# A mixture-of-experts stage with eight weight buffers, eight gather buffers, and gathers that leave the pad slots out

## The chip, the cores and the metric

The kernel runs on one core of a Trainium2 chip, as one program. The metric is the device time of one execution in microseconds. Three runs of the kernel before took 1096.12, 1101.08 and 1098.8 us; their median is 1098.8 us.

## The reference, cut to what matters

The reference is a two-layer decoder on 8 sequences of 128 tokens with 256 features (1024 tokens in all). Six stages, A to F, follow each other, each with a residual sum and a layer norm: self attention (A), cross attention (B), a mixture of 64 experts (C), linear attention (D), a cross attention with windows (E), and a mixture of 8 experts with a shared one (F). The change lies in stage C:

```
logits = x @ gate_weight.T                       # 1024 tokens, 64 experts
routing_weights, selected_experts = top_k(softmax(logits), 8)
routing_weights /= routing_weights.sum(-1)
for every expert e:                              # dense form of the reference
    gate, up = split(x @ wgu[e])                 # 256 -> 2 x 96
    final += combine[:, e] * ((silu(gate) * up) @ wd[e])   # 96 -> 256
x = layernorm(x + final)
```

Each token needs 8 of the 64 experts, so 8192 pairs of token and expert are computed.

## The kernel before, in words

Everything up to the routing is done in dense tiles of 128 tokens. Stage C is sparse. The 8192 pairs are sorted by expert into slots, and each expert's slots are filled up with pads to a multiple of 128. A tile is 128 slots of one expert. The program is written for the worst case, `NT = TOP0 * T // P + E0 - 1` = 127 tiles, so it always runs 127 tiles with 16256 slots, of which 8192 hold a pair; the other 8064 are pads, some within a tile, some in tiles that are all pads. Tables built on VectorE (`dve_tables`) say which expert a tile has (`eidx`), which token a slot has (`tidx`), and in which 8 slots a token's results lie (`sidx`). In `tidx` a pad is 0, so a pad's gather fetches token 0.

Each tile goes through these steps, and each is a stream of its own engine with semaphores between them:

- SyncE (`sp_sparse`): `tile_weights` loads the tile's expert weights from HBM (128 rows of 640 floats, 320 KB) into one of `NW` = 4 buffers `wraw`. It first reads the expert's number into a register (`value_load`), and then waits until `down` of the tile that had the buffer four tiles earlier is done (`S_down`). `tile_rows` stores a finished tile of results (128 rows of 256 floats, 128 KB) to `slot_rows` in HBM.
- GpSimd (`pool_sparse`): `tile_tokens` issues an indirect DMA that gathers 128 rows of `token_rows` (256 features and 64 routing weights each, 160 KB a tile) into one of `NX` = 4 buffers `xg`.
- TensorE: `x_T` (two transposes), `gate_up` (waits for the weights' semaphore `m_w` first), `h_T` and `down`. Step s of its loop runs `x_T(s + 1)`, `gate_up(s)`, `h_T(s - 1)`, `down(s - 2)` in that order.
- ScalarE: `x_copy`, `gate` (SiLU), and `y_copy` into one of `NX` = 4 buffers `yst`; `y_copy(i)` waits until the store of tile i - 4 has landed.
- VectorE: `slot_weights` picks the routing weight of each slot, `hidden` multiplies, `h_copy` copies.

SyncE's loop over the tiles sets the order of the loads and stores on its one queue:

```
for i in range(NW):
    tile_weights(i)
for i in range(NT):
    if i + NW < NT:
        tile_weights(i + NW)
    tile_rows(i)
    if i == 8:
        for M in ("D", "E"):
            for t, src in loads[M]:
                sp.dma_start(t[...], src).then_inc(S(f"{M}_loaded"), 16)
```

At i = 8 it thus also issues the 21 loads of stages D and E. When the last store has landed, GpSimd gathers each token's 8 results back from `slot_rows` (`token_slots`, 64 gathers of 128 rows) into `fin`, which lies in the scratch `held1`, VectorE sums them (`expert_sums`), and stage D begins. The scratches `held0`, `held1` and `held2` share their memory with the buffers `shared` of later stages.

Of the kernel before, what the change touches and what calls it, by code (L numbers as in the profile page):

```python
# [38 lines left out]
XC = D + E0  # L39
NX = 4  # L40
ROUND = 12582912.0
# [7 lines left out]
def build(nc, a, out):  # L49

    ctx = ExitStack()
    with ctx:
# [166 lines left out]
        def hold(n, width):  # L219
            nonlocal at_  # L220
            out = [held[:, at_ + u * width:at_ + (u + 1) * width] for u in range(n)]
            at_ += n * width
            assert at_ <= held.shape[1]
            return out

        xg, yst = hold(NX, XC), hold(NX, D)
        xT2, sg2, h2, hT2 = hold(2, D), hold(2, I0), hold(2, I0), hold(2, P)
        picked, wcol = hold(2, E0), hold(1, NX)[0]
# [15 lines left out]
        SUMS = {"counts": 1, "slots": 2, "ends": 3, "experts": 4}  # L244
        USED = [16 * len(range(k, NT, NX)) for k in range(NX)]
        token_rows = nc.dram_tensor("token_rows", [T, XC], F32).ap()
# [34 lines left out]
        def loaded(eng, layer):  # L281

            eng.wait_ge(S(f"{layer}_loaded"), 16 * len(loads[layer]))

        def settle(eng):
# [93 lines left out]
        def sp_sparse(sp):  # L379

            rows = token_rows.rearrange("(b p) n -> p b n", p=P)
            cm = ROUTE["B"]["cm"].rearrange("p (b n) -> p b n", n=E0)
            for h in range(2):
                four = slice(4 * h, 4 * h + 4)
                sp.wait_ge(S("xn"), nb("B", 4 * h + 4))
                settle(sp)
                sp.dma_start(rows[:, four, 0:D], X[:, four, :]).then_inc(S("S_rows"), 16)
                sp.wait_ge(S("B_cm"), h + 1)
                settle(sp)
                sp.dma_start(rows[:, four, D:XC], cm[:, four, :]).then_inc(S("S_rows"), 16)  # L390
            sp.wait_ge(S("S_tables"), TABLE["experts"])
            settle(sp)

            def tile_weights(i):

                expert = sp.value_load(eidx[0:1, i:i + 1], min_val=0, max_val=E0 - 1)
                if i >= NW:
                    sp.wait_ge(S("S_down"), i - NW + 1)
                    settle(sp)
                sp.dma_start(wraw[i % NW][:, 0:CW], a["C_w"][bass.ds(expert, 1)].rearrange("o p n -> p (o n)"))\  # L400
                  .then_inc(S(f"m_w{i % NW}"), 16)

            def tile_rows(i):

                sp.wait_ge(S("S_y"), i + 1)
                settle(sp)
                sp.dma_start(slot_rows[i * P:(i + 1) * P, :], yst[i % NX]).then_inc(S(f"m_t{i % NX}"), 16)

            for i in range(NW):
                tile_weights(i)  # L410
            for i in range(NT):
                if i + NW < NT:
                    tile_weights(i + NW)
                tile_rows(i)
                if i == 8:
                    for M in ("D", "E"):
                        for t, src in loads[M]:
                            sp.dma_start(t[tuple(slice(None) for _ in t.shape)], src).then_inc(S(f"{M}_loaded"), 16)
# [728 lines left out]
        def pe_sparse(pe):  # L1147
# [40 lines left out]
            def gate_up(i):  # L1188

                pe.wait_ge(S(f"m_w{i % NW}"), 16 * (i // NW + 1))  # L1190
                pe.wait_ge(S("S_xt"), i + 1)
                if i >= 2:
                    pe.wait_ge(S("S_h"), i - 1)
                for c in range(C):
                    mm = pe.matmul(ps[:, 2 + i % 2, 0:2 * I0], xT2[i % 2][:, c * P:(c + 1) * P],  # L1195
                                   wraw[i % NW][:, c * 2 * I0:(c + 1) * 2 * I0], start=(c == 0), stop=(c == C - 1))
                mm.then_inc(S("S_gu"), 1)
# [8 lines left out]
            def down(i):  # L1206

                pe.wait_ge(S("S_ht"), i + 1)
                if i >= 2:
                    pe.wait_ge(S("S_y"), i - 1)  # L1210
                pe.matmul(ps[:, 6 + i % 2, 0:D], hT2[i % 2][0:I0, :], wraw[i % NW][0:I0, C * 2 * I0:CW], start=True,  # L1211
                          stop=True).then_inc(S("S_down"), 1)
# [410 lines left out]
        def act_sparse(act):  # L1623
# [15 lines left out]
            def y_copy(i):  # L1639

                act.wait_ge(S("S_down"), i + 1)
                if i >= NX:
                    act.wait_ge(S(f"m_t{i % NX}"), 16 * (i // NX))
                act.activation(yst[i % NX], ps[:, 6 + i % 2, 0:D], ACT.Copy).then_inc(S("S_y"), 1)  # L1644

# [180 lines left out]
        def dve_tables(dve, choose):  # L1826
# [41 lines left out]
            dve.wait_ge(S("S_sums"), SUMS["experts"] + B)  # L1868
            dve.tensor_copy(tidx[:, :], ps[:, 5, 0:P]).then_inc(S("S_tables"), 1)

# [36 lines left out]
        def expert_sums(dve, b):  # L1907
# [6 lines left out]
            t = fin[b % 2]  # L1914
            dve.wait_ge(S(f"S_x{b % 2}"), USED[b % 2] + 16 * TOP0 * (b // 2 + 1))
            then(dve.tensor_tensor(t[:, 0:4 * D], t[:, 0:4 * D], t[:, 4 * D:8 * D], ALU.add), 1)
# [305 lines left out]
        def dve_moe(dve, L):  # L2222

            def step(x, k, t, j):
# [5 lines left out]
                if k < 2:  # L2230
                    dve.wait_ge(S("m_spread"), (1, 3, 2, 4)[2 * k + t])
                    if t == 0 and not first(j):
                        dve.wait_ge(S(f"m_t{k}"), (j * 16 + USED[k]))
                elif t == 0:
                    dve.wait_ge(S(f"m_t{k}"), (j * 16 + 16 + USED[k]))
                dve.tensor_tensor(a2[t], a1[t], wbc[k][:, t * HALF:(t + 1) * HALF], ALU.mult)\  # L2236
# [152 lines left out]
        def pool_split(pool, L, x, u, k, j):  # L2389

            pool.wait_ge(S(f"m_w{k}"), (j * 16 + 16 + USED[k]))
            settle(pool)
# [36 lines left out]
        def pool_sparse(pool):  # L2429

            def tile_tokens(i):

                if i >= NX:
                    pool.wait_ge(S("S_xtr"), i - NX + 1)
                    pool.wait_ge(S("S_wsel"), i - NX + 1)
                    settle(pool)
                pool.indirect_dma_start(xg[i % NX], None, token_rows, bass.IndirectOffsetOnAxis(tidx[:, i:i + 1], 0))\  # L2437
                    .then_inc(S(f"S_x{i % NX}"), 16)

            def token_slots(b):  # L2440
# [4 lines left out]
                for k in range(TOP0):  # L2445
# [10 lines left out]
            for k in range(NX):  # L2456
                pool.wait_ge(S(f"S_x{k}"), USED[k])
            pool_biases(pool)
            for k in range(NX):
                pool.wait_ge(S(f"m_t{k}"), USED[k])  # L2460
            settle(pool)
            for b in range(5):
                token_slots(b)
            pool.wait_ge(S("S_x0"), USED[0] + 16 * TOP0 * 3)
            pool_roots(pool, "C", 0)
            for b in range(5, B):
                token_slots(b)
            pool.wait_ge(S("S_x1"), USED[1] + 16 * TOP0 * 4)
            pool_roots(pool, "C", 1)
# [11 lines left out]
def constants():  # L2481
# [147 lines left out]
```

## Time and profile before

| | us |
|---|---|
| median of three runs | 1098.8 |
| the profiled execution's own time | 1097.69 |
| its span in the profile | 1095.9 |
| TensorE busy (matmul) in the span | 829.9 |
| GpSimd busy | 324.4 |
| first gather of a tile issued, at | 218.96 |
| first gather of the results issued, at | 613.27 |

The two last lines, read from the span's start, bound the stage of the expert tiles: 394.3 us. The page shows it in slices 9 to 22 of 40 (27.4 us each), where the DMA engines move 173 to 255 GB/s and TensorE is busy two to seven tenths. A time in the rows is counted from the span's start; the execution's own time is 1.8 us longer than the span.

### The profile page before, as it was taken

Reading aid. Unit: us, or ns where it says so; the run is one execution under the profiler, and the core shown is the slowest. Engines: PE = TensorE matmul, PEld = TensorE weight load, DVE = VectorE, ACT = ScalarE, POOL = GpSimd, SP = SyncE. Lnnn points to the kernel's source line nnn. Section 1 sums busy time; section 2 is a strip of 40 time slices with the busy share of each in tenths; the row PEclk is TensorE's granted clock in tenths of the full one; section 3 lists DMA queues with packets and bytes.
Section 4 is the critical chain, followed back from the end, with each engine's and each line's share of the span. In section 5 each row is a group of like instructions: output and inputs, shape, how many; then the busy total and the mean of one; then the engine's idle time right before and its main releaser. Section 6 shows DMA issues by size and latency. Waiting matters only on the chain. (4 is left out here: it accounts for less than half of the span.)

```text
span 1095.9 us, 19301 instructions
## 1 busy us (share of the span) xinstructions
PE 829.9 (76%) x5734; PEld 633.4 (58%) x5734; DVE 544.7 (50%) x1870; ACT 435.0 (40%) x1033; POOL 324.4 (30%) x505
## 2 busy tenths in 40 slices
PE   6999997662665565766655805689999998999994
PEld 5788884351544454544444402356778786688883
DVE  3776786921222222222223124767888884555555
ACT  4778772031333233333222102123477775432231
POOL 1121222041233333233223476632100103344340
PEclk9999998887899999899888956889999999999997
DMA  6000000169688878788777332201111112375501
GB/s 222 2 2 2 2 21 30 49 175 255 188 226 221 228 214 223 209 230 223 188 182 173 110 105 77 68 6 27 41 31 38 34 25 74 62 166 120 112 20 39
DMA packets 73033, 121.05 MB, mean 110 GB/s; under 512 B 15337, under 2 KB 43797, under 8 KB 72798
## 3 DMA queue, kind: packets, MB, share of 16 engines
q1 hardware_dynamic: 63482, 90.46, 29.8%
q0 software_dynamic: 9456, 29.44, 11.4%
q8 instruction: 45, 0.74, 0.3%
q14 instruction: 50, 0.41, 0.1%
HBM read 95.51 MB, written 19.57 MB: 105 GB/s over the span
## 5 line engine op out<-in xcount | busy, mean ns | idle before, releaser
L1195 PE MATMUL ps<-wraw,held 128*128 128x192 f32 x508 | 127.1, 377 | 153.8 <-DMA wraw<-in_C_w 153.7
L2437 POOL DMA_INDIRECT held<-token_rows,f x127 | 120.3, 948 | 294.0 <-DVE held L1878 172.5
L1195 PEld LDWEIGHTS ps<-wraw,held 128*128 128x128 f32 x508 | 88.7, 209 | 181.7 <-DMA wraw<-in_C_w 181.5
L1895 DVE COPY held<-ps 96x128 f32<-96x128 f32 x127 | 36.5, 288 | 290.0 <-PE ps L1204 290.0
L1637 ACT ACTIVATE held<-ps 128x96 f32<-128x96 f32 x127 | 31.9, 251 | 222.4 <-PE ps L1195 222.4
L1142 PE MATMUL ps<-shared 128*128 128x512 f32 x408 | 100.3, 395 | 0.0
L2297 POOL TENSOR_SCALAR newton<-agg 128x1 f32<-128x1 f32 x32 | 7.1, 223 | 290.5 <-DVE agg L1710 290.4
L1142 PEld LDWEIGHTS ps<-shared 128*128 128x128 f32 x408 | 77.1, 190 | 17.8 <-issue 1.5
L1211 PE MATMUL ps<-wraw,held 96*128 96x256 f32 x254 | 82.9, 410 | 0.0
L2447 POOL DMA_INDIRECT held<-slot_rows,sidx x64 | 62.7, 979 | 33.5 <-issue 18.8
L1644 ACT ACTIVATE held<-ps 128x256 f32<-128x256 f32 x127 | 48.8, 384 | 45.0 <-PE ps L1211 45.0
L1630 ACT ACTIVATE held<-ps 128x256 f32<-128x256 f32 x127 | 48.1, 378 | 38.8 <-PE ps L1185 38.1
L2034 DVE CUSTOM_DVE_ANT_0 ps<-ps,c_smask_bf 128x256 f32<-128x256 f32 x128 | 52.0, 448 | 15.2 <-PE ps L933 15.2
L510 PE MATMUL ps<-c_ident_bf 128*128 128x512 bf16 x207 | 53.8, 401 | 2.1 <-DVE mcol L2028 1.0
L1185 PE MATMUL ps<-c_ident,held 128*128 128x128 f32 x254 | 52.6, 291 | 2.8 <-DMA held<-token_rows,f 2.8
L1672 ACT ACTIVATE shared<-pT 128x512 fp32r<-128x512 f32 x34 | 21.5, 633 | 73.1 <-DVE pT L2236 73.1
L1185 PEld LDWEIGHTS ps<-c_ident,held 128*128 128x128 f32 x254 | 38.6, 153 | 19.1 <-DMA held<-token_rows,f 3.5
L1726 DVE TENSOR_REDUCE mx<-ps 128x8 f32<-128x1024 f32 x32 | 39.0, 1220 | 21.2 <-PE ps L584 21.2
L2399 POOL CAST shared<-wraw 128x512 fp32r<-128x512 f32 (+1 forms) x34 | 23.8, 700 | 76.5 <-PE ps L1246 72.6
L1211 PEld LDWEIGHTS ps<-wraw,held 96*128 96x128 f32 x254 | 41.8, 207 | 5.9 <-DVE held L1895 0.3
L1246 PE MATMUL ps<-shared 128*128 128x512 f32 x136 | 42.4, 393 | 0.2 <-DVE al L2239 0.2
L2239 DVE TENSOR_TENSOR al<-pT,shared 128x512 fp32r<-128x512 f32 x34 | 30.4, 893 | 23.8 <-ACT shared L1672 23.8
(278 smaller groups left out, 1952.2 us busy)
## 6 DMA issues: line engine op xcount, KB each, us to landing
wraw<-in_C_w SPq DMA_DIRECT2D x127, 320.0 KB, 3.7
slot_rows<-held SPq DMA_DIRECT2D x127, 128.0 KB
kbd<-combine_F SPq DMA_DIRECT2D x15, 512.0 KB
wraw<-in_F_w SPq DMA_DIRECT2D x17, 384.0 KB, 6.9
kbd<-kbd SPq DMA_DIRECT2D x96, 32.0 KB, 1.9
held<-token_rows,f POOLq DMA_INDIRECT x127, 4.7
kT<-kbd SPq DMA_DIRECT2D x48, 32.0 KB, 1.8
c_ctx_t<-in_ctx_t SPq DMA_DIRECT2D x1, 1024.0 KB, 8.5
```

The lines of the kernel that those rows point to most:

```text
L510: pe.matmul(ps[:, bank, :], ident16[:, :], bc(ident16[:, :], 1, 4), start=True, stop=True, skip_group_check=True)
L1142: mm = pe.matmul(GU[t][s], w[u][:, (c * 2 + s) * P:(c * 2 + s + 1) * P], xx[:, c, t * HALF:(t + 1) * HALF], start=(i == 0), stop=(i == 5))
L1185: mm = pe.transpose(ps[:, i % 2, c * P:(c + 1) * P], xg[i % NX][:, c * P:(c + 1) * P], ident[:, :])
L1195: mm = pe.matmul(ps[:, 2 + i % 2, 0:2 * I0], xT2[i % 2][:, c * P:(c + 1) * P], wraw[i % NW][:, c * 2 * I0:(c + 1) * 2 * I0], start=(c == 0 ...
L1211: pe.matmul(ps[:, 6 + i % 2, 0:D], hT2[i % 2][0:I0, :], wraw[i % NW][0:I0, C * 2 * I0:CW], start=True, stop=True).then_inc(S("S_down"), 1)
L1246: mm = pe.matmul(Y[:, 2 * m + t, :], w[u][:, (4 + m) * P:(5 + m) * P], x_[t][:, :], start=(first(x) and i == 0), stop=False, skip_group_ch ...
L1630: act.activation(xT2[i % 2], ps[:, i % 2, 0:D], ACT.Copy).then_inc(S("S_xt"), 1)
L1644: act.activation(yst[i % NX], ps[:, 6 + i % 2, 0:D], ACT.Copy).then_inc(S("S_y"), 1)
L1726: dve.reduce_max(mx[u][:, :], s3, AX.X).then_inc(S("mx"), 1)
L2034: top_ = dve.tensor_tensor_reduce(s_, s_, smask[1][:, :], 1.0, float(LOWEST), ALU.add, ALU.max, accum_out=m4[:, g0 + k % 3 - 1, 1, o:o + 1])
L2437: pool.indirect_dma_start(xg[i % NX], None, token_rows, bass.IndirectOffsetOnAxis(tidx[:, i:i + 1], 0))\
L2447: pool.indirect_dma_start(fin[b % 2][:, k * D:(k + 1) * D], None, slot_rows, bass.IndirectOffsetOnAxis(sidx[:, col:col + 1], 0))\
```

## The change

It has three parts.

1. Weights: eight buffers (`NC` = 8) in place of four. Four are `wraw`, four more lie in `held1`; these take the semaphores of the finished loads A0 to A3 and count on from their values. SyncE loads eight tiles ahead: eight loads stand before its loop, and `tile_weights(i + 8)` ahead of `tile_rows(i)`.
2. Gathers: eight buffers `xg` (`NX` = 8). The results' buffers `yst` stay four (`NY` = 4). To make room in `held0`, `xT2`, `sg2` and `h2` move to `e[1]`, `hT2` to `f[1]`.
3. Pads: the constant `S_token` is lowered by T = 1024 and `tidx` gets 1024 added back, so a slot with a token has the same index as before and a pad has 1024. The gather has `bounds_check=T - 1, oob_is_err=False`: an index over 1023 is left out, and the buffer keeps what it held. So that it holds numbers from the start, GpSimd sets the eight buffers to zero once, ahead of the first gather.

The order of the instructions on SyncE, at the last loads ahead of the loop and the loop's first turn. Before (wraw0 to wraw3 are the four weight buffers, held0 has the results):

```order
L400 DMA wraw3<-in_C_w 128x640
L396 TENSOR_LOAD f0
L396 ISA x2
L400 ISA [waits S_down]
L400 DMA wraw0<-in_C_w 128x640
L407 DMA slot_rows<-held0 128x256 [waits S_y]
```

After (held1 has the four further buffers):

```order
L417 DMA held1<-in_C_w 128x640
L413 TENSOR_LOAD f0
L413 ISA x2
L417 ISA [waits S_down]
L417 DMA wraw0<-in_C_w 128x640
L424 DMA slot_rows<-held0 128x256 [waits S_y]
```

The turn itself is the same: a register load, a wait for `down`, a weight load, a wait for the results, a store. The weight load that stands in it is for four tiles later than it was.

GpSimd, from the end of stage B to the gathers of the results. Before:

```order
L2302 TENSOR_TENSOR rstd<-newton 128x1 [waits newton]
L2437 DMA held<-token_rows,f 128x320 [waits S_rows,S_tables]
L2437 DMA held<-token_rows,f 128x320 x3
L2437 DMA held<-token_rows,f 128x320 [waits S_xtr,S_wsel] x123
L2377 CAST shared<-arena 96x1408 [waits S_x3,S_x2,D_loaded,S_x1,S_x0]
```

After:

```order
L2319 TENSOR_TENSOR rstd<-newton 128x1 [waits newton]
L2471 MEMSET held 128x2560 [waits sub]
L2454 DMA held<-token_rows,f 128x320 [waits S_tables,S_zero,S_rows]
L2454 DMA held<-token_rows,f 128x320 x7
L2454 DMA held<-token_rows,f 128x320 [waits S_xtr,S_wsel] x119
L2394 CAST shared<-arena 96x1408 [waits S_x5,S_x4,S_x6,S_x3,S_x7,S_x2,D_loaded,S_x1,S_x0]
```

The memset stands ahead of the first gather; eight gathers, not four, are issued without a wait on a tile.

The diff, cut to its core:

```diff
-NX = 4
+NX = 8
+NY = 4
+NC = 8
...
-        xg, yst = hold(NX, XC), hold(NX, D)
-        xT2, sg2, h2, hT2 = hold(2, D), hold(2, I0), hold(2, I0), hold(2, P)
+        xg, yst = hold(NX, XC), hold(NY, D)
+        xT2, sg2, h2 = ([e[1][:, at_ + u * w:at_ + (u + 1) * w] for u in range(2)]
+                        for at_, w in ((0, D), (2 * D, I0), (2 * D + 2 * I0, I0)))
+        hT2 = [f[1][:, u * P:(u + 1) * P] for u in range(2)]
+        cw = [w[:, 0:CW] for w in wraw] + [held1[:, u * CW:(u + 1) * CW] for u in range(NC - NW)]
...
+        def weights_sem(i):
+
+            k = i % NC
+            return S(f"m_w{k}") if k < NW else S(f"A{k - NW}_loaded")
+
+        def weights_before(i):
+
+            k = i % NC
+            return 0 if k < NW else 16 * len(loads[f"A{k - NW}"])
...
-                if i >= NW:
-                    sp.wait_ge(S("S_down"), i - NW + 1)
+                if i >= NC:
+                    sp.wait_ge(S("S_down"), i - NC + 1)
                     settle(sp)
-                sp.dma_start(wraw[i % NW][:, 0:CW], a["C_w"][bass.ds(expert, 1)].rearrange("o p n -> p (o n)"))\
-                  .then_inc(S(f"m_w{i % NW}"), 16)
+                sp.dma_start(cw[i % NC], a["C_w"][bass.ds(expert, 1)].rearrange("o p n -> p (o n)"))\
+                  .then_inc(weights_sem(i), 16)
...
-            for i in range(NW):
+            for i in range(NC):
                 tile_weights(i)
             for i in range(NT):
-                if i + NW < NT:
-                    tile_weights(i + NW)
+                if i + NC < NT:
+                    tile_weights(i + NC)
                 tile_rows(i)
...
-                pe.wait_ge(S(f"m_w{i % NW}"), 16 * (i // NW + 1))
+                pe.wait_ge(weights_sem(i), 16 * (i // NC + 1) + weights_before(i))
...
-                if i >= NX:
-                    act.wait_ge(S(f"m_t{i % NX}"), 16 * (i // NX))
-                act.activation(yst[i % NX], ps[:, 6 + i % 2, 0:D], ACT.Copy).then_inc(S("S_y"), 1)
+                if i >= NY:
+                    act.wait_ge(S(f"m_t{i % NY}"), 16 * (i // NY))
+                act.activation(yst[i % NY], ps[:, 6 + i % 2, 0:D], ACT.Copy).then_inc(S("S_y"), 1)
...
-            dve.tensor_copy(tidx[:, :], ps[:, 5, 0:P]).then_inc(S("S_tables"), 1)
+            dve.tensor_scalar(tidx[:, :], ps[:, 5, 0:P], float(T), None, ALU.add).then_inc(S("S_tables"), 1)
...
-                pool.indirect_dma_start(xg[i % NX], None, token_rows, bass.IndirectOffsetOnAxis(tidx[:, i:i + 1], 0))\
+                pool.indirect_dma_start(xg[i % NX], None, token_rows, bass.IndirectOffsetOnAxis(tidx[:, i:i + 1], 0),
+                                        bounds_check=T - 1, oob_is_err=False)\
                     .then_inc(S(f"S_x{i % NX}"), 16)
...
+            pool.wait_ge(S("sub"), 4 * B)
+            settle(pool)
+            pool.memset(held[:, 0:NX * XC], 0.0).then_inc(S("S_zero"), 1)
+            pool.wait_ge(S("S_zero"), 1)
             pool.wait_ge(S("S_rows"), 64)
...
-    c["S_token"] = (token[:, None] + P * np.arange(B)[None, :]).astype(np.float32)
+    c["S_token"] = (token[:, None] + P * np.arange(B)[None, :] - T).astype(np.float32)
```

## Rows read from the trace of the kernel before

**Rows 1.** Groups by line, 300 to 500 us: count | busy, mean ns | idle before, releaser.

```profile
L1195 PE MATMUL ps<-wraw,held 128*128 128x192 f32 x284 | 68.1, 365 | 74.9 <-DMA wraw<-in_C_w 74.9
L2437 POOL DMA_INDIRECT held<-token_rows,f x71 | 67.1, 945 | 134.1 <-DVE held L1878 110.4 <-PE ps L1185 21.2 <-issue 2.5
```

**Rows 2.** Timeline, 525 to 530 us, TensorE and SyncE's queue: start, duration, engine, line.

```profile
525.59 0.34 SPq L400 DMA_DIRECT2D wraw<-in_C_w  x1
526.10 0.92 PE L1195 MATMUL ps<-wraw,held 128*128 128x192 f32 x4 [0.53 <-DMA wraw<-in_C_w]
...
529.79 0.92 PE L1195 MATMUL ps<-wraw,held 128*128 128x192 f32 x4 [2.01 <-DMA wraw<-in_C_w]
```

**Rows 3.** Timeline of SyncE's queue: the four loads ahead of the loop.

```profile
196.40 0.37 SPq L400 DMA_DIRECT2D wraw<-in_C_w  x1
...
199.78 0.34 SPq L400 DMA_DIRECT2D wraw<-in_C_w  x1
```

**Rows 4.** Timeline of SyncE's queue: the loop's first turns, and those around i = 8.

```profile
229.35 0.35 SPq L400 DMA_DIRECT2D wraw<-in_C_w  x1
...
231.06 0.56 SPq L400 DMA_DIRECT2D wraw<-in_C_w  x1
...
253.05 0.42 SPq L418 DMA_DIRECT2D arena<-in_D_wqk  x1
...
268.29 0.34 SPq L400 DMA_DIRECT2D wraw<-in_C_w  x1
268.74 0.36 SPq L407 DMA_DIRECT2D slot_rows<-held  x1
269.92 0.45 SPq L400 DMA_DIRECT2D wraw<-in_C_w  x1
```

**Rows 5.** Timeline of TensorE: two steps with no wait for weights.

```profile
227.30 0.82 PE L1195 MATMUL ps<-wraw,held 128*128 128x192 f32 x4
...
228.71 0.49 PE L1195 MATMUL ps<-wraw,held 128*128 128x192 f32 x2
```

**Rows 6.** DMA queues, 300 to 500 us: packets, MB, share of 16 engines.

```profile
q1 hardware_dynamic: 20215, 32.26, 56.2%
q0 software_dynamic: 3369, 11.48, 23.5%
```

**Rows 7.** Busy time by stretch: stretch, its length, engines, TensorE's clock, DMA share, GB/s.

```profile
15.00:20.00 5.00, 3.99 (x32) 2.92 (x28) 4.01 (x5) 2.76 (x6) 0.00 (x0) 1.00 1.00 394
260.00:262.00 2.00, 0.00 (x0) 0.00 (x0) 0.00 (x0) 0.00 (x0) 0.00 (x0) 0.80 1.09 414
300.00:350.00 50.00, 31.17 (x163) 24.20 (x162) 12.78 (x71) 16.35 (x55) 17.00 (x18) 0.98 0.81 222
500.00:530.00 30.00, 17.43 (x94) 13.41 (x93) 7.61 (x44) 9.75 (x32) 10.39 (x11) 1.00 0.86 224
```

**Rows 8.** Tile wraw: from a load's issue to its landing.

```profile
DMA to landing us min/median/max: 2.9/3.8/16.3
```

**Rows 9.** Timeline of GpSimd and SyncE's queue: both ends of the stage.

```profile
178.24 0.19 POOL L2302 TENSOR_TENSOR rstd<-newton 128x1 f32<-128x1 f32 x1
218.96 1.24 POOL L2437 DMA_INDIRECT held<-token_rows,f  x1 [40.53 <-DVE f L1869]
220.51 0.96 POOL L2437 DMA_INDIRECT held<-token_rows,f  x1 [0.30 <-issue]
221.77 0.95 POOL L2437 DMA_INDIRECT held<-token_rows,f  x1 [0.30 <-issue]
...
609.08 1.88 SPq L407 DMA_DIRECT2D slot_rows<-held  x3
...
613.27 0.99 POOL L2447 DMA_INDIRECT held<-slot_rows,sidx  x1 [10.68 <-DMA slot_rows<-held]
```

**Rows 10.** Groups by line on GpSimd, the whole span.

```profile
L2351 POOL MEMSET vE<- 128x768 f32 x3 | 2.1, 727 | 0.0
```

**Rows 11.** DMA queues, 613.3 to 660 us, where only gathers of results run.

```profile
q0 software_dynamic: 1728, 4.72, 35.9%
```

**Rows 12.** DMA queues, the whole span.

```profile
q0 software_dynamic: 9456, 29.44, 11.4%
```

More of the change, by code:

```diff
@@ L222, in hold @@
             at_ += n * width
-            assert at_ <= held.shape[1]
+            assert at_ <= held.shape[1], at_
             return out
-        xg, yst = hold(NX, XC), hold(NX, D)
-        xT2, sg2, h2, hT2 = hold(2, D), hold(2, I0), hold(2, I0), hold(2, P)
+        xg, yst = hold(NX, XC), hold(NY, D)
[3 more added lines that the diff above has]
+        cw = [w[:, 0:CW] for w in wraw] + [held1[:, u * CW:(u + 1) * CW] for u in range(NC - NW)]
         picked, wcol = hold(2, E0), hold(1, NX)[0]
@@ L244, in build @@
         SUMS = {"counts": 1, "slots": 2, "ends": 3, "experts": 4}
-        USED = [16 * len(range(k, NT, NX)) for k in range(NX)]
+        GATHERED = [16 * len(range(k, NT, NX)) for k in range(NX)]
+        STORED = [16 * len(range(k, NT, NY)) for k in range(NY)]
+        WEIGHED = [16 * len(range(k, NT, NC)) for k in range(NC)]
         token_rows = nc.dram_tensor("token_rows", [T, XC], F32).ap()
@@ L406, in tile_rows @@
                 settle(sp)
-                sp.dma_start(slot_rows[i * P:(i + 1) * P, :], yst[i % NX]).then_inc(S(f"m_t{i % NX}"), 16)
-            for i in range(NW):
+                sp.dma_start(slot_rows[i * P:(i + 1) * P, :], yst[i % NY]).then_inc(S(f"m_t{i % NY}"), 16)
+            for i in range(NC):
                 tile_weights(i)
             for i in range(NT):
-                if i + NW < NT:
-                    tile_weights(i + NW)
+                if i + NC < NT:
+                    tile_weights(i + NC)
                 tile_rows(i)
@@ L1195, in gate_up @@
                     mm = pe.matmul(ps[:, 2 + i % 2, 0:2 * I0], xT2[i % 2][:, c * P:(c + 1) * P],
-                                   wraw[i % NW][:, c * 2 * I0:(c + 1) * 2 * I0], start=(c == 0), stop=(c == C - 1))
+                                   cw[i % NC][:, c * 2 * I0:(c + 1) * 2 * I0], start=(c == 0), stop=(c == C - 1))
                 mm.then_inc(S("S_gu"), 1)
@@ L1210, in down @@
                     pe.wait_ge(S("S_y"), i - 1)
-                pe.matmul(ps[:, 6 + i % 2, 0:D], hT2[i % 2][0:I0, :], wraw[i % NW][0:I0, C * 2 * I0:CW], start=True,
+                pe.matmul(ps[:, 6 + i % 2, 0:D], hT2[i % 2][0:I0, :], cw[i % NC][0:I0, C * 2 * I0:CW], start=True,
                           stop=True).then_inc(S("S_down"), 1)
@@ L1914, in expert_sums @@
             t = fin[b % 2]
-            dve.wait_ge(S(f"S_x{b % 2}"), USED[b % 2] + 16 * TOP0 * (b // 2 + 1))
+            dve.wait_ge(S(f"S_x{b % 2}"), GATHERED[b % 2] + 16 * TOP0 * (b // 2 + 1))
             then(dve.tensor_tensor(t[:, 0:4 * D], t[:, 0:4 * D], t[:, 4 * D:8 * D], ALU.add), 1)
@@ L2232, in step @@
                     if t == 0 and not first(j):
-                        dve.wait_ge(S(f"m_t{k}"), (j * 16 + USED[k]))
+                        dve.wait_ge(S(f"m_t{k}"), (j * 16 + STORED[k]))
                 elif t == 0:
-                    dve.wait_ge(S(f"m_t{k}"), (j * 16 + 16 + USED[k]))
+                    dve.wait_ge(S(f"m_t{k}"), (j * 16 + 16 + STORED[k]))
                 dve.tensor_tensor(a2[t], a1[t], wbc[k][:, t * HALF:(t + 1) * HALF], ALU.mult)\
@@ L2389, in pool_split @@
         def pool_split(pool, L, x, u, k, j):
-            pool.wait_ge(S(f"m_w{k}"), (j * 16 + 16 + USED[k]))
+            pool.wait_ge(S(f"m_w{k}"), (j * 16 + 16 + WEIGHED[k]))
             settle(pool)
@@ L2456, in pool_sparse @@
             for k in range(NX):
-                pool.wait_ge(S(f"S_x{k}"), USED[k])
+                pool.wait_ge(S(f"S_x{k}"), GATHERED[k])
             pool_biases(pool)
-            for k in range(NX):
-                pool.wait_ge(S(f"m_t{k}"), USED[k])
+            for k in range(NY):
+                pool.wait_ge(S(f"m_t{k}"), STORED[k])
             settle(pool)
@@ L2463, in pool_sparse @@
                 token_slots(b)
-            pool.wait_ge(S("S_x0"), USED[0] + 16 * TOP0 * 3)
+            pool.wait_ge(S("S_x0"), GATHERED[0] + 16 * TOP0 * 3)
             pool_roots(pool, "C", 0)
@@ L2467, in pool_sparse @@
                 token_slots(b)
-            pool.wait_ge(S("S_x1"), USED[1] + 16 * TOP0 * 4)
+            pool.wait_ge(S("S_x1"), GATHERED[1] + 16 * TOP0 * 4)
             pool_roots(pool, "C", 1)
```

## The prediction

> **What bounds the kernel now.** I read the groups by line first, then the timeline of a few tiles, the queue of SyncE, the DMA queues and the busy time by stretch.
>
> The stage of the expert tiles runs from GpSimd's first gather at 218.96 to its first gather of results at 613.27, 394.3 us for 127 tiles, 3.10 us a tile [rows 9]. In its middle, 300 to 500 us, 71 tiles pass (284 matmuls of `gate_up`, four a tile), 2.82 us each. TensorE sits idle 74.9 us of the 200 ahead of `gate_up`, all of it for the weights' DMA [rows 1]. No other engine's wait stands there: GpSimd waits for VectorE to free a gather buffer, so the gathers are ahead of need.
>
> The wait is a matter of lead, not only of bytes. The load issued at 525.59 goes into a buffer that `down` has just freed, and its tile is two steps away: it serves the `gate_up` at 529.79, which waited 2.01 us [rows 2]. From issue to landing a load takes 3.8 us in the median and never under 2.9 [rows 8]. A step that needs no waiting takes TensorE 1.41 us (227.30 to 228.71) [rows 5], so two steps are shorter than the load. The DMA engines, meanwhile, are at a share of 0.81 and 222 GB/s, while they reach 394 GB/s in 15 to 20 us [rows 7].
>
> **The change part by part.**
>
> Eight weight buffers. The lead becomes six steps. Six steps of 1.41 us are 8.5 us, over twice the median landing of 3.8 us, so the wait as such goes. What is late next? Three candidates, each with a price per tile.
>
> SyncE's queue. A turn issues one load and one store, with a register load between. Where nothing held it back, right after the loads of D and E, load to load took 1.63 us (268.29 to 269.92); the loop's first turn took 1.71 (229.35 to 231.06) [rows 4]. The loads ahead of the loop come every 1.13 us ((199.78 - 196.40) / 3) [rows 3], and a store's own turn adds the rest. So SyncE cannot go under about 1.63 us a tile. Today that is hidden in 2.82.
>
> The Trainium skill, "DMA: Bandwidth & Descriptors", section "Latency and other measured facts", gives a floor of about 600 ns for such a register load. With the two issues of 0.34 and 0.36 us that alone would be an estimate of 1.3 us, and TensorE's 1.41 would decide; the rows have 1.63, and they decide.
>
> TensorE: 1.41 us a step [rows 5], under SyncE's 1.63. Its other partners need less: GpSimd issues a gather every 1.26 us (220.51 to 221.77) [rows 9].
>
> The DMA engines. A tile moves 320 KB of weights, 128 KB of stores and 160 KB of gathers. In 300 to 500 us the queue of SyncE holds 56.2% and that of GpSimd 23.5% of the engines [rows 6], which over 71 tiles is 1.58 and 0.66 us a tile.
>
> Pads left out. 8192 of 16256 slots hold a pair, so the gathers shrink to 0.504: 0.66 becomes 0.33 us. The sum is 1.92 us a tile, an upper bound as long as packets of the two queues don't overlap; but shares over 1 stand in the trace (1.09 at 414 GB/s in 260 to 262 us [rows 7]), so they do overlap. The lower bound is the bytes, 327.7 + 131.1 + 82.6 = 541 KB a tile, at the 394 GB/s of loads alone: 1.37 us. Gathers alone need no more: 4.72 MB at a share of 0.359 of 46.7 us [rows 11] is 281 GB/s of busy engine.
>
> The Trainium skill, "HBM Reference", section "Specifications", has about 425 GB/s for a core that streams alone and about 358 as the share of each of two. By 425 a tile's bytes would take an estimated 1.27 us, by 358 1.51, both below SyncE's turn; the 394 GB/s of the trace lies between.
>
> So a tile costs between 1.63 (SyncE, with the DMA hidden) and 1.92 us (DMA with no overlap). Loads that arrive unevenly will make both show. I take the middle, 1.775 us.
>
> Eight gather buffers. They lift no wait that ends last today [rows 1]; I cost them at nothing. They let the gathers be issued ahead when the DMA rings get fuller, and that is the cover they give.
>
> The bounds check on GpSimd. No row shows a gather with it. A plain one takes 0.945 us [rows 1] and the issue 0.30 between two [rows 9]. Leaving out half of the rows could make it cheaper, down to about half, the check dearer, up to double (1.89). Cheaper saves nothing, since 1.26 us is hidden below 1.775. I take the same 0.945. It stays hidden up to 1.775 - 0.30 = 1.48 us.
>
> Stores. `yst` stays at four buffers, and a store now goes into the queue behind up to six weight loads. `y_copy` of tile i + 4 waits for the store of tile i. If the DMA engines keep up, the loads ahead have landed and the store finds a short queue; if they don't, the engines are the bound anyway and this wait only moves TensorE's idle time. Cost nothing beyond the DMA's price.
>
> The loads of D and E. They occupy SyncE from 253.05 to the next weight load at 268.29, 15.2 us [rows 4]. With SyncE as pace maker, these 15.2 us come on top of the turns in full; the eight buffers hide them only if SyncE has slack elsewhere, which I don't assume.
>
> The memset of 128 x 2560 on GpSimd: 768 columns take 0.727 us [rows 10], so about 2.4 us. GpSimd is idle from 178.4 to 218.96 [rows 9]; it is hidden. The four loads more ahead of SyncE's loop take 4 x 1.13 = 4.5 us from 200.9 on, before the first gather: hidden. VectorE's copy of `tidx` becomes an addition of the same size: nothing.
>
> **The sum.** SyncE's loop begins as before at 229.35 [rows 4], since it waits for the first `down`. Then 119 turns with a load and a store: 119 x 1.775 = 211.2. The loads of D and E: 15.2. Eight turns with a store alone, at a little over TensorE's pace: 8 x 1.5 = 12.0. From the last store's issue to the first gather of results today: 613.27 - 610.6 = 2.7 (three stores within 609.08 to 610.96) [rows 9]. That ends the stage at 229.35 + 211.2 + 15.2 + 12.0 + 2.7 = 470.5 where it was 613.27: 142.8 us less. All behind it is unchanged and starts so much earlier. The profiled execution took 1097.69 us, 1.1 under the median; less 142.8 it is 954.9. I predict 955.
>
> **The rivals.**
>
> The DMA engines are the bound. For it: a share of 0.81 already today [rows 7], and mixed reads and writes that never ran at 394 GB/s for long. Against: today's share counts overlapped packets twice. At 1.92 us a tile: 119 x 1.92 = 228.5, stage end 487.7, time 972. If stores, gathers and loads disturb each other to 2.16 us, it is 1000.
>
> The pads are not saved: a row left out costs the engines as much as one fetched. Nothing in the trace speaks for or against. Then 1.58 + 0.66 = 2.24 us a tile, 119 x 2.24 = 266.6, time 1010, from the DMA's bound alone.
>
> The checked gather is dearer, and GpSimd becomes the bound. At double, 1.89 + 0.30 = 2.19 us, 127 gathers from 218.96 end at 497.1; with some 12 us for the last tile the stage ends near 509, time 993.
>
> On the other side: the same mechanism with a check made index by index. GpSimd's gathers then fill the stage, and slower than before begins where 127 x (g + 0.30) + 12 exceeds 394.3, at g = 2.71 us, nearly three times today's 0.945. At g = 3.2 us it is 127 x 3.5 + 12 = 456.5, 62 us more than today: 1160. Against it: the count of indices is the same 128, and each is only compared with one number.
>
> **How the numbers follow.** The forecast, SyncE and DMA near each other at 1.60 to 1.85 us: 52%, its own range 934 to 964. The DMA bound, 964 to 1000: 27%. Pads not saved or the DMA worse, 1000 to 1060: 8%. The gather at up to double, around 993: 5%. Slower than before: 4%. SyncE quicker than its rows, below 932: 4%. The range from 932 to 1000 holds the first two and about half of the fourth, some 82%. What a measurement of this kernel can tell from no change is about 0.5%, 5.5 us; only the last rival ends on the slow side, and little ends near zero: faster 0.95, same 0.01, slower 0.04.
>
> **What would show each step right or wrong.** In the changed profile TensorE's idle time ahead of `gate_up` for the weights should shrink from 75 of 200 us to under 15 in the middle of the stage. SyncE's queue should show load to load near 1.7 us with few waits; if it waits long for `down`, SyncE is not the pace maker. The DMA queue of GpSimd, 29.44 MB over the span now [rows 12], should move 8064 x 1280 B = 10.3 MB less, and the rate in the stage should rise to about 300 GB/s. Gathers of L2454 should stay near 0.95 us. A stage that still lasts over 300 us would make the prediction wrong; so would a stretch behind the stage that does not simply move forward.

## The result and the profile after

The changed kernel took 943.5 us in the median (941.76 to 949.68, four runs); the kernel before took 1097.46 us on the same chip. The ratio is 0.862, with a 95% interval of 0.855 to 0.869. The prediction was 955 us with a range of 932 to 1000.

The profiled execution, by the lines of the table of before:

| | us |
|---|---|
| the profiled execution's own time | 941.76 |
| its span | 939.9 |
| TensorE busy (matmul) | 794.2 |
| GpSimd busy | 333.5 |
| first gather of a tile issued, at | 218.30 |
| first gather of the results issued, at | 455.29 |

The stage of the expert tiles, between the two last lines, takes 237.0 us. It lost 157.3 us and the span 156.0, so what lies outside the stage has merely moved forward, to within 2 us. In what follows an experiment is read by two numbers: its timed ratio to the kernel before, and the length of the stage, first gather to first result gather, in its profiled execution (one per run, so a few us of it are no evidence by themselves: the time behind the stage varies between 480.7 and 489.8 us over the runs).

The groups by line from 300 to 440 us answer to [rows 1]. A row has the number of instructions, their busy time, the mean of one in ns, and the idle time ahead of them with what ended it:

```profile
L2454 POOL DMA_INDIRECT held<-token_rows,f x81 | 80.8, 997 | 56.9 <-DVE held L1895 29.4 <-issue 26.5 <-PE ps L1202 0.9
L1212 PE MATMUL ps<-held,e 128*128 128x192 f32 x168 | 36.1, 338 | 8.3 <-issue 8.2
L1212 PE MATMUL ps<-wraw,e 128*128 128x192 f32 x164 | 35.0, 336 | 5.2 <-issue 5.0
L1661 ACT ACTIVATE held<-ps 128x256 f32<-128x256 f32 x82 | 31.5, 384 | 70.9 <-DMA slot_rows<-held 67.1 <-PE ps L1228 3.8
```

`gate_up` is L1212, now in two rows, one for each half of the weight buffers. The 332 matmuls are 83 tiles in 140 us, 1.69 us a tile where it was 2.82. TensorE's idle time ahead of them is 13.5 us of 140 (it was 74.9 of 200 [rows 1]), and the profile names no weight load as its end any more. That is less than it seems: "issue" is time for which the profile names no releaser, and the profile of this kernel has no landing time for its weight loads. At least the longest such gap of the stage is a wait for weights:

```profile
264.85 1.62 PE L1212 MATMUL ps<-wraw,e 128*128 128x192 f32 x4 [15.45 <-issue]
```

It ends 6.7 us behind the first weight load that SyncE issues after the loads of D and E (258.12, below). How much of the 13.5 us is for weights too isn't shown. What has grown is ScalarE's wait in `y_copy` (L1661) for the store that must leave the result buffer: 67.1 us, 0.82 us a tile. That looks like the new bound. It isn't one, as the experiments show.

SyncE's queue from its first turn, in order of time (start, length, instruction), answers to [rows 4]:

```profile
228.50 0.34 SPq L417 DMA_DIRECT2D wraw<-in_C_w  x1
228.95 0.36 SPq L424 DMA_DIRECT2D slot_rows<-held  x1
230.13 0.33 SPq L417 DMA_DIRECT2D wraw<-in_C_w  x1
230.57 0.37 SPq L424 DMA_DIRECT2D slot_rows<-held  x1
231.75 0.33 SPq L417 DMA_DIRECT2D wraw<-in_C_w  x1
...
241.51 0.33 SPq L417 DMA_DIRECT2D wraw<-in_C_w  x1
241.95 0.39 SPq L424 DMA_DIRECT2D slot_rows<-held  x1
242.39 0.43 SPq L435 DMA_DIRECT2D arena<-in_D_wqk  x1
...
258.12 0.35 SPq L417 DMA_DIRECT2D wraw<-in_C_w  x1
...
443.69 0.34 SPq L417 DMA_DIRECT2D held<-in_C_w  x1
```

And this is all that SyncE waited for from 225 to 445 us (line, releaser, us in total, times, longest):

```profile
SPq L305 <- PE ps L1228: 23.7, 1, 23.7
```

That single wait is for the first `down`, before the first turn. From then on no wait of SyncE stands in the profile: 118 turns follow each other, 1.64 us in the median, one of them with 15 us for the loads of D and E. An engine in a loop that never waits, while its partners do, sets the pace. The rest of the machine, by stretch (its length; busy us of TensorE, of its weight loads PEld, of VectorE, ScalarE and GpSimd, with the number of instructions; granted clock, DMA share, GB/s), answers to [rows 7]:

```profile
300.00:350.00 50.00, 43.91 (x259) 37.41 (x260) 22.56 (x116) 23.30 (x87) 28.56 (x29) 1.00 0.99 331
350.00:400.00 50.00, 46.44 (x274) 39.01 (x271) 23.63 (x121) 24.85 (x92) 30.06 (x31) 1.00 0.99 323
400.00:440.00 40.00, 36.35 (x214) 30.77 (x214) 18.68 (x95) 19.16 (x71) 21.78 (x22) 1.00 0.93 276
```

The DMA share is 0.99 in the first 100 us; read by itself, that makes the DMA engines the bound, a rival of the prediction. TensorE is busy 88% to 93%. So three candidates stand close together, and only experiments can part them.

### The profile page after: what moved, and what is told of

The parts are those of the page before. It is cut to its first block and busy times, and to the rows that moved or that the text cites. A ratio compares the mean times of both kernels' runs of the same rounds, so it can differ in the third digit from the quotient of the medians.

```text
span 939.9 us, 19421 instructions
## 1 busy us (share of the span) xinstructions
PE 794.2 (84%) x5733; PEld 616.9 (66%) x5734; DVE 554.0 (59%) x1870; ACT 423.6 (45%) x1033; POOL 333.5 (35%) x506
## 3 DMA queue, kind: packets, MB, share of 16 engines
q0 software_dynamic: 9456, 19.15, 7.1%
## 5 line engine op out<-in xcount | busy, mean ns | idle before, releaser
L1661 ACT ACTIVATE held<-ps 128x256 f32<-128x256 f32 x127 | 48.8, 384 | 114.5 <-DMA slot_rows<-held 104.7
L1159 PE MATMUL ps<-shared 128*128 128x512 f32 x408 | 100.4, 395 | 0.0
L1912 DVE COPY f<-ps 96x128 f32<-96x128 f32 x127 | 36.4, 287 | 69.0 <-PE ps L1221 69.0
L1212 PE MATMUL ps<-wraw,e 128*128 128x192 f32 x256 | 56.5, 345 | 22.6 <-issue 22.2
L1904 DVE SCALAR_TENSOR_TENSOR e<-e,held,ps 128x96 f32<-128x96 f32 x127 | 39.4, 310 | 58.4 <-ACT e L1654 57.5
L1647 ACT ACTIVATE e<-ps 128x256 f32<-128x256 f32 x127 | 48.0, 378 | 39.2 <-PE ps L1202 39.1
L1212 PE MATMUL ps<-held,e 128*128 128x192 f32 x252 | 53.6, 335 | 9.4 <-issue 9.3
L1212 PEld LDWEIGHTS ps<-wraw,e 128*128 128x128 f32 x256 | 41.9, 197 | 27.8 <-issue 26.9
L1202 PE MATMUL ps<-c_ident,held 128*128 128x128 f32 x254 | 49.7, 277 | 3.5 <-DMA held<-token_rows,f 3.3
L2416 POOL CAST shared<-wraw 128x512 fp32r<-128x512 f32 (+1 forms) x34 | 23.9, 702 | 76.4 <-PE ps L1263 72.6
L1212 PEld LDWEIGHTS ps<-held,e 128*128 128x128 f32 x252 | 39.3, 189 | 15.1 <-issue 14.7
L1202 PEld LDWEIGHTS ps<-c_ident,held 128*128 128x128 f32 x254 | 35.8, 143 | 17.8 <-DMA held<-token_rows,f 5.3
L2245 DVE TENSOR_TENSOR e<-e,ps 128x512 f32<-128x512 f32 x34 | 23.4, 688 | 34.0 <-PE ps L1159 31.3
```

The source lines that it names most:

```text
L1159: mm = pe.matmul(GU[t][s], w[u][:, (c * 2 + s) * P:(c * 2 + s + 1) * P], xx[:, c, t * HALF:(t + 1) * HALF], start=(i == 0), stop=(i == 5))
L1202: mm = pe.transpose(ps[:, i % 2, c * P:(c + 1) * P], xg[i % NX][:, c * P:(c + 1) * P], ident[:, :])
L1647: act.activation(xT2[i % 2], ps[:, i % 2, 0:D], ACT.Copy).then_inc(S("S_xt"), 1)
L1661: act.activation(yst[i % NY], ps[:, 6 + i % 2, 0:D], ACT.Copy).then_inc(S("S_y"), 1)
L1904: dve.scalar_tensor_tensor(h2[i % 2], sg2[i % 2], wcol[:, i % NX:i % NX + 1], ps[:, 2 + i % 2, I0:2 * I0], ALU.mult, ALU.mult).then_inc(S( ...
```

## The experiments

All but the last three change one thing of the changed kernel (or put one thing of the kernel before back). The stage of the changed kernel, 237.0 us, is the yardstick.

| run | edit | ratio [95%] | stage, us |
|---|---|---|---|
| changed kernel | | 0.862 [0.855, 0.869] | 237.0 |
| e6 | four weight buffers | 0.973 [0.969, 0.978] | 356.5 |
| e1 | no gather fetches anything | 0.863 [0.859, 0.868] | 236.5 |
| e2 | no expert number read by SyncE | 0.849 [0.843, 0.854] | 217.6 |
| e3 | stores issued by ScalarE | 0.847 [0.842, 0.853] | 218.9 |
| e4 | pads fetched, all from row 0 | 0.896 [0.892, 0.900] | 269.9 |
| e5 | pads fetched, each from its own row | 0.865 [0.861, 0.868] | 241.7 |
| e8 | four gather buffers | 0.860 [0.855, 0.865] | 239.6 |
| e9 | loads of D and E early | 0.859 [0.852, 0.865] | 225.1 |
| e7 | e3 and e9 together | 0.832 [0.827, 0.836] | 205.0 |
| e10 | e7 with six result buffers | 0.834 [0.827, 0.841] | 202.5 |
| e11 | e7 with e5's pads | 0.850 [0.844, 0.856] | 215.9 |

**Is it the weights' lead? (e6)**

```diff
-NC = 8
+NC = 4
```

> The changed kernel with four weight buffers again; the pads stay left out, the gather buffers stay eight. Theory L (the lead of the loads is what the buffers bought): a load still has two steps, TensorE waits at nearly every tile; with fewer bytes beside it a load lands somewhat sooner than in 3.8 us, so some 2.4 to 2.6 us a tile where it was 2.82 before, and the stage takes 330 to 360 us against 394 before and 237 with eight. Theory B (the bytes are what cost): the stage falls to under 280 us with four buffers as well.

The ratio was 0.973 and the stage 356.5 us, within the 330 to 360 expected, though at about 2.7 us a tile in the middle where 2.4 to 2.6 was. TensorE waits for weights again; its waits from 225 to 430 us:

```profile
PE ps L1212 <- DMA wraw<-in_C_w: 79.9, 65, 13.8
```

So the lead carries most of it: 119.5 of the 157.3 us go with it. Without it, what is left (no row 0 for the pads, and eight gather buffers) takes 37.8 us off the stage; without the pads part (e4 below), the lead and the gather buffers take 124.4 off. The sum, 162.2, is close to the 157.3 of both together: the two parts hardly overlap (the gather buffers stand in both numbers, but they are worth little, as e8 below shows).

**Who sets the new pace: the DMA engines, the result buffers, or SyncE? (e1, e2, e3)**

e1 takes bytes from the DMA engines: every index is out of bounds, so no token's row is fetched at all, and the tiles compute on zeros.

```diff
-  dve.tensor_scalar(tidx[:, :], ps[:, 5, 0:P], float(T), None, ALU.add)
+  dve.tensor_scalar(tidx[:, :], ps[:, 5, 0:P], float(2 * T), None, ALU.add)
```

> The changed kernel with every slot's index out of bounds, so that all 127 gathers are issued and fetch nothing; the expert sums are left out by that. The stage's turn on SyncE was 1.69 us on average in the changed kernel, at a DMA share of 0.99 and 331 GB/s. Theory S (SyncE's turn is the pace, the DMA engines have room): the turn stays at 1.63 to 1.69 us, the time at 938 to 944 us. Theory D (the DMA engines are the pace at 331 GB/s): 459 KB a tile in place of 541 take 1.39 us, TensorE's 1.41 decides, 119 x 0.28 = 33 us less, about 910. Theory Y (the four result buffers are the pace: ScalarE waited 104.7 us for stores to land): stores land sooner with less traffic, so in between, about 925.

e2 takes work from SyncE: the weights' address is a constant, so the register load is gone; the bytes are as many, but they are the weights of other experts.

```diff
-  expert = sp.value_load(eidx[0:1, i:i + 1], min_val=0, max_val=E0 - 1)
...
-  sp.dma_start(cw[i % NC], a["C_w"][bass.ds(expert, 1)]...)
+  sp.dma_start(cw[i % NC], a["C_w"][i * E0 // NT:i * E0 // NT + 1]...)
```

> The changed kernel without SyncE's register load of the expert's number: tile i loads the weights of a fixed expert (the same count of loads and bytes, the experts in rising order), so the routing to experts is left out. Theory S: SyncE's turn drops from 1.63 to about 0.9 us (two issues of 0.34 and 0.36 and their waits), the pace goes to TensorE at 1.41 to 1.5 us, 119 x 0.2 to 0.28 = 24 to 33 us less: 910 to 920. Theory D: the bytes are the same, 541 KB at 331 GB/s are 1.64 us: 940 to 944, with SyncE now waiting. Theory Y: unchanged, 940 to 944.

e3 leaves all of it in and moves the store to ScalarE's queue, one step behind the `y_copy` that it stores.

```diff
# sp_sparse
-                tile_rows(i)
# the loop of ScalarE
+                if s >= 3:
+                    tile_rows(s - 3)
```

> The changed kernel with the stores of the results issued from ScalarE's queue, one step after their copy, in place of SyncE's. SyncE's turn is then a register load and a weight load, 1.13 us. Theory S: the pace goes to TensorE or ScalarE (1.02 us of work and 0.36 of issue a tile), 1.41 to 1.5 us: 910 to 922. Theory D: 1.64 us as before, 940 to 944. Theory Y: a store no longer stands behind weight loads in one queue and lands sooner; the same 910 to 922 as S, but ScalarE's wait for landed stores, 104.7 us, must fall to near nothing, which S alone does not ask for.

e1 changed nothing: 236.5 us of stage where it was 237.0, ratio 0.863. e2 and e3, which move as many bytes as the changed kernel, took 19.4 and 18.1 us off the stage; their times, 924.6 and 924.5 us, lie 2.5 to 5 us over what Theory S had and well under the 940 of the others. The windows from 300 to 350 us of e1, e2 and e3, in this order, have the reason (the last two columns are DMA share and GB/s):

```profile
300.00:350.00 50.00, 44.65 (x262) 37.33 (x261) 22.58 (x118) 24.10 (x88) 28.71 (x30) 1.00 0.92 272
```

```profile
300.00:350.00 50.00, 48.94 (x298) 42.49 (x297) 25.70 (x133) 26.75 (x100) 32.92 (x33) 1.00 1.03 372
```

```profile
300.00:350.00 50.00, 48.53 (x294) 41.47 (x293) 25.68 (x132) 28.87 (x97) 32.33 (x33) 1.00 1.02 369
```

With 18% fewer bytes moved in the window the share is still 0.92 and the pace the same; with all of the bytes there, the same engines move 372 GB/s where the changed kernel asked for 331. So the DMA engines had room at a share of 0.99 and 331 GB/s. Nor are e2's other weights what made it faster, since e3 loads the same ones as the changed kernel and gains as much. SyncE in e2 now waits, and in e3 too; its waits from 219 to 435 us, first e2, then e3:

```profile
SPq L305 <- PE ps L1227: 56.8, 63, 29.6
SPq L305 <- ACT held L1660: 41.5, 68, 2.0
```

```profile
SPq L305 <- PE ps L1221: 59.3, 96, 23.7
```

In both SyncE is ahead of its partners and no longer the pace maker, and the tile goes toward TensorE's 1.41 us: the median turn of e2 is 1.42. ScalarE's wait for the landed store, 104.7 us over the whole stage of the changed kernel, didn't set its pace. With four result buffers as before it went to 27.5 us in e3 (L1654) but only to 66.2 in e2 (L1660), and the stage became as short in both. First e3, then e2:

```profile
ACT held L1654 <- DMA slot_rows<-held: 27.5, 41, 1.6
```

```profile
ACT held L1660 <- DMA slot_rows<-held: 66.2, 74, 14.3
```

**What are the pads worth? (e4, e5)**

e4 puts the gathers back as they were: pads have index 0, there is no bound.

```diff
-  dve.tensor_scalar(tidx[:, :], ps[:, 5, 0:P], float(T), None, ALU.add)
+  dve.tensor_copy(tidx[:, :], ps[:, 5, 0:P])
...
-                                         bounds_check=T - 1, oob_is_err=False)
```

> The changed kernel with the old indices: a pad is token 0 again and is fetched; eight weight and gather buffers stay. Theory S: the turn stays at 1.63 to 1.7 us, the time within 5 us of 943.5. Theory D: 623 KB a tile at 331 GB/s take 1.88 us, 119 x (1.88 - 1.69) = 23 us more: about 966. GpSimd's gather should go back from 0.997 to 0.948 us.

e5 fetches as many rows as e4, but the pad in lane p has index p, so that 128 rows are read once each and not one row over and over.

```diff
+  pad = held1[:, 4 * CW:4 * CW + P]
+  dve.tensor_scalar(pad, ps[:, 5, 0:P], 0.0, token_of[:, 0:1], ALU.is_equal, ALU.mult)
-  dve.tensor_scalar(tidx[:, :], ps[:, 5, 0:P], float(T), None, ALU.add)
+  dve.scalar_tensor_tensor(tidx[:, :], ps[:, 5, 0:P], float(T), pad, ALU.add, ALU.add)
...
-                                         bounds_check=T - 1, oob_is_err=False)
```

> Pads are fetched again as in the run with pads fetched, but the pad in lane p fetches row p in place of row 0, so the 128 rows of an all-pad gather are different ones. From the first gather to the first gather of results that run took 269.9 us, the changed kernel 237.0. Theory B (the bytes are what costs): the same bytes, 262 to 270 us. Theory H (fetching one row over and over is what costs; in the late stretch of all-pad tiles that run moved 264 GB/s where it moved 362 at 300 to 350 us): 623 KB at 350 GB/s are 1.78 us a tile, so 245 to 252 us.

e4 took 976.5 us (0.896), more than either expectation had (within 5 us of 943.5, or 966). e5 took 947.9 us (0.865): its interval overlaps that of the changed kernel, though it fetches 10.3 MB more, and its stage of 241.7 us is even under the 245 to 252 of Theory H. In the stretch from 400 to 430 us the tiles are all pads (the changed kernel gathers 0.01 MB there). The DMA queues there (packets, MB, share of the 16 engines; q1 holds loads and stores, q0 gathers), first of e4, then of e5, then of the changed kernel:

```profile
q1 hardware_dynamic: 3550, 5.64, 54.7%
q0 software_dynamic: 582, 2.00, 40.6%
```

```profile
q1 hardware_dynamic: 5104, 8.15, 76.4%
q0 software_dynamic: 853, 2.91, 25.0%
```

```profile
q1 hardware_dynamic: 5161, 8.23, 90.9%
q0 software_dynamic: 830, 0.01, 1.6%
```

In e4 2.00 MB of gathers hold the engines for 40.6% of the stretch, in e5 2.91 MB for 25.0%: 2.4 times as long for a MB, when all of it comes from one row of HBM. In the changed kernel the 830 packets of rows left out took 1.6%. The loads behind come later (13 tiles pass in e4, 18 in the changed kernel). Of the 32.9 us that e4's stage is longer, 28.2 belong to the one row and the remaining 4.7, little for one execution, to the bytes. Why a row that is read over and over is slow stays open; no run parts the memory from the queue.

The third pair of rows says one thing more. The changed kernel moves 8.23 MB on q1 at a share of 90.9%, e5 8.15 MB at 76.4% in the same time, with gathers beside them. So the share that a MB takes is no fixed price; what sets it isn't shown.

**Eight gather buffers (e8)**

```diff
-NX = 8
+NX = 4
```

> The changed kernel with four gather buffers again; eight weight buffers and the pads left out stay. The prediction costed the eight at nothing: four turns of 1.64 us are 6.6 us, a gather takes 1.0 us to issue and 2.5 to land. Theory N: the stage stays at 235 to 240 us. Theory G (the gathers would be late when the DMA engines are at a share of 0.99): TensorE waits for gathers, 245 us or more.

The ratio was 0.860, the stage 239.6 us. With four buffers TensorE's weight loads for `x_T` (L1202) wait for token rows, from 225 to 440 us:

```profile
PEld ps L1202 <- DMA held<-token_rows,f: 33.7, 53, 2.2
```

That wait lies beside SyncE's turns, so it costs 2.6 us of the stage at most, and nothing that the timed runs can tell.

**The loads of D and E (e9), and with the stores on ScalarE (e7)**

```diff
             for i in range(NC):
                 tile_weights(i)
+            for M in ("D", "E"):
+                for t, src in loads[M]:
+                    sp.dma_start(...)
             for i in range(NT):
...
-                if i == 8:
-                    for M in ("D", "E"):
-                        ...
```

> Edit: the changed kernel, only the 21 loads of stages D and E are issued by SyncE right behind the first eight weight loads, where it is idle until the first down, and no longer within turn 8. Theory S (SyncE's turn is the pace): the stage loses the 15.7 us that these loads held SyncE, from 237.0 to about 221 to 223 us, and the turn stays 1.64 us; ratio to the kernel before about 0.847. Rival (the loads of D and E were mostly hidden by the eight weights ahead, or their 21 transfers cost the DMA engines the same time wherever they stand): the stage stays at 233 us or more.

e7 has this edit and that of e3.

> The stores on ScalarE's queue as in the third run, and the 21 loads of stages D and E issued right behind the first eight weight loads in place of at tile 8. SyncE waited 23.7 us there for the first down, and they take it 15.7 us. Theory S (those loads held up the queue and cost their 15.7 us in full): the stage falls from 218.9 us to 203 to 207, the ratio to the kernel before from 0.847 to about 0.833. Theory K (the eight loads ahead and TensorE's slack hid them): the stage stays within 5 us of 218.9.

e9's stage is 225.1 us, 11.9 less; its ratio of 0.859, where about 0.847 was expected, can't be told from the changed kernel's, so the stage of one execution alone speaks here. Its first turn and the issue of its last load:

```profile
227.77 0.35 SPq L417 DMA_DIRECT2D wraw<-in_C_w  x1
...
429.43 0.34 SPq L417 DMA_DIRECT2D held<-in_C_w  x1
```

That is 118 turns in 201.66 us, 1.709 each. The changed kernel has 118 in 215.19, one of which holds the loads of D and E (241.51 to 258.12, 16.61 us); the other 117 take 1.697 each. So 15.0 us went, and 3.1 came back in three places: 1.4 in the turns, 1.1 between the first gather and the first turn, 0.6 at the end. e9 missed its expectation of 221 to 223 by these. The pair e3 and e7 is the clearer one: with SyncE no longer the pace maker, the same move took 13.9 us (218.9 to 205.0) and the ratio from 0.847 to 0.832, intervals apart. The loads of D and E hold up the tiles in either case, since a SyncE that issues them for 15 us issues no weights.

e7 beats both kernels: 909.9 us, 0.832 of the kernel before.

**What bounds e7? (e10, e11)**

e10 adds two result buffers:

```diff
-NY = 4
+NY = 6
...
-        xg, yst = hold(NX, XC), hold(NY, D)
+        xg = hold(NX, XC)
+        yst = hold(4, D) + [held1[:, 4 * CW + u * D:4 * CW + (u + 1) * D] for u in range(NY - 4)]
```

> Edit: e7 (stores from ScalarE's queue, loads of D and E early) with six result buffers in place of four; the two more lie in held1 behind the four weight buffers. In e7 ScalarE still waited 28.7 us of the stage for a store to land before it could write a result buffer. Theory R (that wait still sets part of the pace): it goes to under 5 us and the stage from 205 to about 192 to 199 us, toward TensorE's 1.41 us a step; ratio about 0.82. Rival (TensorE's own step with the DMA engines at 368 GB/s is the floor, the wait is only where the lateness shows): the stage stays at 203 to 207 us and the waiting moves to TensorE, for weights or for token rows.

e11 adds e5's edit of the pads to e7.

> Edit: e7 with every slot fetched: the pad in lane p fetches token p, no index is out of bounds. It moves 619 KB a tile in place of 541. Theory D (once SyncE no longer sets the pace, the DMA engines do, at about the 368 GB/s that e7 reached): 619 KB need 1.68 us a tile in place of about 1.54, the stage goes from 205 to about 218 to 224 us, ratio about 0.845. Rival (TensorE's step and its partners set the pace of e7, the DMA engines have room): the stage stays within 4 us of e7 and the rate rises to about 400 GB/s.

In e10 ScalarE's wait for stores is gone from the trace, and yet the stage is 202.5 us and the ratio 0.834, e7's within the interval. Two windows of e10:

```profile
300.00:350.00 50.00, 48.62 (x295) 42.07 (x294) 23.52 (x131) 29.75 (x98) 32.58 (x33) 1.00 1.02 370
350.00:400.00 50.00, 50.00 (x317) 44.77 (x315) 25.69 (x140) 31.76 (x106) 33.72 (x34) 1.00 1.01 338
```

In the second, TensorE is busy 50.00 of 50 us at 1.43 us a tile, so its own step is the bound there. In the first a tile takes 1.52 us at 370 GB/s (33 tiles, by 132 matmuls of `gate_up`); what adds the 0.1 us isn't shown. The theory that the wait for the stores sets part of e7's pace (192 to 199 us) failed. e11 has 10.9 us more stage than e7 (0.850 against 0.832, intervals apart) at this rate:

```profile
300.00:350.00 50.00, 47.97 (x279) 39.20 (x278) 24.45 (x124) 27.56 (x93) 29.24 (x31) 1.00 1.04 387
```

It lies between the two expectations (13 to 19 us, or up to 4): the engines gave 387 GB/s where 368 was assumed, and that carries 619 KB in 1.60 us, not in TensorE's 1.41. Leaving the pads' bytes out is thus worth nothing that the timed runs can tell while SyncE sets the pace (4.7 us of the stage), and 10.9 us of the stage when it doesn't.

## Why the prediction was right, and where not

- **What bounds the kernel before, and the weights' lead: right.** Two steps of lead were less than a landing; e6 shows that without the longer lead the wait for the weights is back, and only 2.7% of the time goes.
- **SyncE is late next: right.** Its turn was put at 1.63 us from [rows 4]; the median turn is 1.64. It is the pace, as e1, e2 and e3 show. The Trainium skill, "DMA: Bandwidth & Descriptors", section "Latency and other measured facts", gives a floor of about 600 ns for a register load; the trace agrees: ahead of the loop four weight loads come every 1.10 us with one (200.39 to 204.03, less 0.34 for the last issue, by three) and every 0.51 us without (e2), 0.59 us apart. What failed is the sum of 1.3 us that stood beside it: a turn has 0.34 us more, between its issues and behind its waits.

```profile
200.39 3.64 SPq L417 DMA_DIRECT2D held<-in_C_w  x4
```

```profile
197.82 1.87 SPq L416 DMA_DIRECT2D held<-in_C_w  x4
```

- **The price of a tile: mis-sized.** This is the step that failed by most. The prediction took the middle, 1.775, between SyncE's 1.63 and a DMA bound of 1.92, which added the shares of two queues. Measured are 1.697 us for a turn without the loads of D and E, so 119 turns take 9.2 us less than the 211.2 in the sum. The upper end was no bound: a share is the time that packets were under way, and e2 moved the same bytes in a median turn of 1.42 us. The likeliest value was SyncE's own turn with a few per cent for irregular ones (94 of 118 turns took under 1.70 us; why the others took longer isn't shown), and not the middle.
- **The pads: right sign, wrong reason.** They were priced by bytes, 0.66 halved to 0.33 us. With eight weight buffers the bytes are worth 4.7 us of the stage (e5), and fetching one row for all 8064 pads, as the kernel before does, 28.2 us (e4 against e5). With four buffers this isn't parted. The prediction had nothing on that row. Its rival that a row left out costs as much as one fetched didn't come about (1.6% of the engines for 830 packets, 25.0% for e5's 853), and its price of 1010 us for pads not saved was dearer than e4, 976.5 us.
- **The loads of D and E: right.** 15.2 us were predicted, 15.0 stand in the turn that has them (16.61 less 1.64), and e9 and e7 got 11.9 and 13.9 of it back.
- **The last eight stores: mis-sized.** 12.0 + 2.7 us were taken from the end of the 119th turn to the results' first gather; it was 9.9 (455.29 less 443.69 and one turn of 1.70), 4.8 less, since TensorE had run ahead of the queue: right behind the last weight load three stores went out within 1.52 us, their results ready.

```profile
444.14 1.52 SPq L424 DMA_DIRECT2D slot_rows<-held  x3
```

- **Eight gather buffers at nothing: right** (e8). **The memset hidden: right;** it took 2.23 us, on an idle GpSimd:

```profile
176.81 2.23 POOL L2471 MEMSET held<- 128x2560 f32 x1
```

- **The bounds check at the same 0.945 us: nearly.** A gather takes 1.000 us over the stage, some 50 ns more, and that is hidden. The rivals with a dearer check did not come about.
- **The stores behind the weight loads at no cost: right for this kernel.** ScalarE's wait in `y_copy` is long, but e2 and e10 show that it doesn't set the pace: e2 is faster with 66.2 us of it left, and e10 no faster than e7 without it.

The terms, measured less predicted, make up the miss: first turn 228.50 against 229.35, -0.9; turns -9.2; loads of D and E -0.2; end of the stage -4.8; together -15.1, and the stage ended at 455.29 where 470.5 was forecast. Behind the stage 2.0 us came back (484.6 us to the end of the span, 482.6 before), so that the profiled execution took 941.76 us where the sum had 954.9.

Of the signs, TensorE's idle time came out a little over the bound: 13.5 of 140 us are 19 of 200, where under 15 was forecast, with the doubt above on what it is for. The rate was 276 to 331 GB/s where about 300 was. The gathers moved 19.15 MB where it was 29.44 [rows 12], 10.29 MB less, as counted:

```profile
q0 software_dynamic: 9456, 19.15, 7.1%
```

## What to carry to other kernels

When a wait for loads ends because the loads are issued earlier, look next at the engine that issues them: count what its loop does in a turn (register loads, waits, issues), and take that turn as the pace if the engine waits for nothing. A long wait elsewhere (here ScalarE's for the stores) and a DMA share near 1 are no proof of a bound; ask for the same bytes faster, or for fewer bytes at the same pace, and see what moves. Pads in a gather should not all name one row: spread them or leave them out.

## What the runs showed of the hardware that was not expected

- Gathers of one row of HBM, over and over, held the DMA engines 2.4 times as long for a MB as gathers of 128 different rows (e4 40.6% of 30 us for 2.00 MB, e5 25.0% for 2.91).
- One core's loads, stores and gathers together ran at 387 GB/s over 50 us (e11), close to the 394 of loads alone over 5 us in [rows 7].
- A DMA share of 0.92 went with 272 GB/s (e1), and 1.03 with 372 (e2): so a share near 1 didn't mean here that the engines were full.
- Rows that an index out of bounds leaves out still count as packets: 9456 on the gathers' queue before [rows 12] and after, with 10.29 MB less.
